# A four-layer graph network: the second layer's query from one premultiplied weight matrix

## What was changed

The product M1 = W_Q W_K^T / sqrt(512) is formed once in the preparation, and layer 1 makes its query in one step, x times M1. Ahead of the product the two turned weight matrices have the mean of each column of W_Q and W_K (over the input dimension) subtracted: the rows of x have mean zero after the layer norm, so this leaves x W unchanged. The means come from sums that ScalarE accumulates while it takes the turned weights from PSUM. Six matrices instead of seven are split and stored, and the loads that follow are one instead of two for layer 1. The order of maxima, row sums and splits in the preparation changes with it. Buffers and semaphores of the first query step go.

```diff
-        SPLIT_ORDER = (K1, M2, Q1, V1, V2, V3, V0)
-        split_at = [w16[:, :, :, :].rearrange("p h k n -> p h (k n)"),
-                    pT[:, :, :, :].rearrange("p r h n -> p (r h n)").rearrange("p (h n) -> p h n", h=2)]
-
-
-        SUM_AFTER_SPLIT = (1, 2, 3, 4, 5, 6)
+        SPLIT_ORDER = (M2, M1, V1, V2, V3, V0)
+        split_at = [pT[:, :, :, :].rearrange("p r h n -> p (r h n)").rearrange("p (h n) -> p h n", h=2),
+                    w16[:, :, :, :].rearrange("p h k n -> p h (k n)")]
+
+
+        SUM_AFTER_SPLIT = (0, 1, 2, 3, 4, 5)
...
-        M2_SLOT = WK1
-        final = [W0T, WV1, WV2T, W3, WQ1, WK1T, M2_SLOT]
+        M2_SLOT, WQ1T, M1_SLOT = WK1, WQ2, WK2
+        final = [W0T, WV1, WV2T, W3, M1_SLOT, M2_SLOT]
...
-        parts_in_m16 = [None, (Q1, K1), (M2,)]
+        parts_in_m16 = [None, (M1,), (M2,)]
...
+            turn_weights(WQ1)
             turn_weights(WV2)
             turn_weights(W0)
+            pe.wait_ge(centred, 2 * KD)
+            product(WQ1T, WK1T)
...
-                def first_query(t):
+                def query(t):
 
                     at_least(pe, me.q_lo, t)
-                    weigh(0, lambda xh, k: xT[:, xh, k, bass.ds(t * P, P)]).then_inc(me.q1_ready, 1)
-
-                def query(t, s):
-
-                    if l == 1:
-                        pe.wait_ge(me.q1_lo, t + 1)
-                        weigh(1, lambda xh, k: q1T[:, xh, k, :]).then_inc(me.q_ready, 1)
-                    else:
-                        at_least(pe, me.q_lo, t)
-                        weigh(0, lambda xh, k: xT[:, xh, k, bass.ds(t * P, P)]).then_inc(me.q_ready, 1)
+                    weigh(0, lambda xh, k: xT[:, xh, k, bass.ds(t * P, P)]).then_inc(me.q_ready, 1)
...
-                                    if c == 0 and l == 1:
-                                        first_query(t + 2)
                                     if c == 2:
-                                        query(t + 2, s)
+                                        query(t + 2)
...
-                    first_query(0) if l == 1 else query(0, 0)
+                    query(0)
                     project(TILES - 1, 1)
-                    if l == 1:
-                        query(0, 0)
                     for c in range(CHUNKS):
                         scores(0, 0, c)
-                        if c == 0 and l == 1:
-                            first_query(1)
                         if c == 2:
-                            query(1, 1)
+                            query(1)
...
+            def take_job(dst, factor=1.0, total=None):
                 act.wait_ge(job_done, job[0] + 1)
                 b = bank[job[0] % 8]
                 job[0] += 1
-                nc.scalar.activation(dst, b[:, 0:dst.shape[-1]], ACT.Copy, scale=factor).then_inc(job_taken, 1)
+                nc.scalar.activation(dst, b[:, 0:dst.shape[-1]], ACT.Copy, scale=factor, accum_out=total).then_inc(job_taken, 1)
 
             for o in range(KD):
-                take_job(slot3(WK1T)[:, o, :])
+                take_job(slot3(WK1T)[:, o, :], total=colsum[:, o:o + 1])
...
             sum_abs(0, 0)
+            for o in range(KD):
+                take_job(slot3(WQ1T)[:, o, :], total=colsum[:, KD + o:KD + o + 1])
             for i in (WV2T, W0T):
                 for o in range(KD):
                     take_job(slot3(i)[:, o, :])
+            for o in range(KD):
+                take_job(slot3(M1_SLOT)[:, o, :], RSQRT_D)
             sum_abs(1, 1)
             act.wait_ge(scales_set, 1)
             for n, which in enumerate(SPLIT_ORDER):
                 if n >= 2:
                     act.wait_ge(split_stored[n % 2], 16 * (n // 2))
-                if which in (V1, V3, Q1):
+                if which in (V1, V3):
...
-                            last = nc.scalar.activation(qT[:, s, 0, :, :], cols3(q_bank[:, :]), ACT.Copy, scale=Q1_SHIFT)
+                            last = nc.scalar.activation(qT[:, s, 0, :, :], cols3(q_bank[:, :]), ACT.Copy, scale=V_SHIFT)
                     last.then_inc(me.q_hi, 1)
-
-                def first_query_hi(t):
-                    act.wait_ge(me.q1_ready, t + 1)
-                    at_least(act, me.q_ready, t)
-                    nc.scalar.activation(q1T[:, 0, :, :], cols3(q_bank[:, :]), ACT.Copy, scale=V_SHIFT)\
-                        .then_inc(me.q1_hi, 1)
...
-            largest(K1, slot(WK1T))
-            for i, w in ((V2, WV2), (V0, W0), (Q1, WQ1), (V1, WV1), (V3, W3)):
+            def centre(i, first, taken):
+
+                dve.wait_ge(job_taken, taken)
+                step(nc.vector.tensor_scalar(colsum[:, first:first + KD], colsum[:, first:first + KD], 1.0 / D, None, ALU.mult))
+                for o in range(KD):
+                    nc.vector.tensor_scalar(slot3(i)[:, o, :], slot3(i)[:, o, :], colsum[:, first + o:first + o + 1], None,
+                                            ALU.subtract).then_inc(centred, 1)
+
+            centre(WK1T, 0, 4)
+            for i, w in ((V2, WV2), (V0, W0), (V1, WV1), (V3, W3)):
                 dve.wait_ge(w_in[w], 16)
                 largest(i, slot(w))
+            dve.wait_ge(job_taken, 10)
+            largest(M2, slot(M2_SLOT))
+            centre(WQ1T, KD, 14)
             for t in range(2):
                 sum_row(t, t)
-            dve.wait_ge(job_taken, 10)
-            largest(M2, slot(M2_SLOT))
-
-            step(largest(7, vq[:, 0:KD]))
-            nc.vector.tensor_scalar(amax[:, 7:8], amax[:, 7:8], 2.0 ** -9, None, ALU.mult).then_inc(bounds_set, 1)
+            dve.wait_ge(job_taken, 26)
+            largest(M1, slot(M1_SLOT))
+
+            step(largest(6, vq[:, 0:KD]))
+            nc.vector.tensor_scalar(amax[:, 6:7], amax[:, 6:7], 2.0 ** -9, None, ALU.mult).then_inc(bounds_set, 1)
             dve.wait_ge(bounds_all, 1)
-            step(nc.vector.tensor_tensor(bound[:, M2:M2 + 1], bound[:, M2:M2 + 1], bound[:, 7:8], ALU.max))
-            powers(bound, scale, inv, [W_TOP] * 6 + [M_TOP])
+            step(nc.vector.tensor_tensor(bound[:, M2:M2 + 1], bound[:, M2:M2 + 1], bound[:, 6:7], ALU.max))
+            powers(bound, scale, inv, [W_TOP] * 4 + [M_TOP] * 2)
 
             nc.vector.tensor_scalar(vq[:, 0:KD], vq[:, 0:KD], scale[:, M2:M2 + 1], 2.0 ** -9, ALU.mult, ALU.mult)\
                 .then_inc(scales_set, 1)
-            dve.wait_ge(job_taken, 18)
             for n, which in enumerate(SPLIT_ORDER):
...
+                        M = (None, M1, M2)[l]
+                        step(nc.vector.tensor_scalar(const[:, 0:1], inv[:, M:M + 1], 0.5, None, ALU.mult))
+                        if l == 2:
...
-                def first_query_lo(t):
-                    dve.wait_ge(me.q1_hi, t + 1)
-                    nc.vector.scalar_tensor_tensor(q1T[:, 1, :, :], cols3(q_bank[:, :]), V_SHIFT, q1T[:, 0, :, :],
-                                                   ALU.mult, ALU.subtract).then_inc(me.q1_lo, 1)
```

More of the change, by code:

```diff
@@ L48 @@
 X_BITS, W_TOP, M_TOP, P_BITS = 10, 14, 13, 14
-Q1_SHIFT = 2.0 ** -24
 V_SHIFT = 2.0 ** -(9 + X_BITS)
@@ L94, in graph_layers @@
 def graph_layers(nc, x, adj, w0, b0, wq1, wk1, wv1, wq2, bq2, wk2, bk2, wv2, bv2, w3, b3, out):
-    split_dram = nc.dram_tensor("split_weights", [7, P, 2 * KD * D], F16, kind="Internal").ap()
+    split_dram = nc.dram_tensor("split_weights", [6, P, 2 * KD * D], F16, kind="Internal").ap()
     turned_dram = nc.dram_tensor("turned_adjacency", [TILES, P, 2, NP], F16, kind="Internal").ap()
-    V0, V1, V2, V3, Q1, K1, M2 = range(7)
+    V0, V1, V2, V3, M1, M2 = range(6)
     LAYERS = range(4)
@@ L121, in graph_layers @@
         junk = m16[:, 1, :, :, :].rearrange("p h k n -> p (h k n)").bitcast(BF16)[:, 0:N]
-        q1T = sb("q1T", [P, 2, KD, P], F16)
+        colsum = sb("colsum", [P, 2 * KD])
         bias = sb("bias", [P, 3, D])
@@ L134, in graph_layers @@
         mhalf = sb("mhalf", [P, TILES])
-        amax = sb("amax", [P, 8])
-        bound = sb("bound", [P, 8])
+        amax = sb("amax", [P, 7])
+        bound = sb("bound", [P, 7])
         scale = sb("scale", [P, 8])
@@ L218, in graph_layers @@
         dve_step = sem("dve_step")
+        centred = sem("centred")
         scales_set = sem("scales_set")
@@ L271, in __init__ @@
                     self.tail_copied = named("tail_copied")
-                if l == 1:
-                        self.q1_ready = named("q1_ready")
-                        self.q1_hi = named("q1_hi")
-                        self.q1_lo = named("q1_lo")
                 if l == 0:
@@ L405, in _ @@
                             else:
-                                sp.wait_ge(L[1].q1_ready, TILES)
+                                sp.wait_ge(L[1].q_ready, TILES)
                             sp.dma_start(m16[:, i, :, :, :].rearrange("p h k n -> p (h k n)"), split_dram[part])\
@@ L688, in _ @@
             job = [0]
-            def take_job(dst, factor=1.0):
+            def take_job(dst, factor=1.0, total=None):
                 act.wait_ge(job_done, job[0] + 1)
@@ L797, in rows @@
```

(44 more changed lines are left out.)

## What the kernel has to compute

```python
x = _layernorm(x + _L0_gnn_ref(x, adj, W0, b0))     # a_norm @ x @ W0.T + b0
# layer 1
HQ = x @ W_Q
HK = x @ W_K
scores = (HQ @ HK.T) * adj / sqrt(512)
attn = softmax(scores, axis=1)
x = _layernorm(x + attn @ (x @ W_V))
# layer 2: q = x @ Wq.T + bq, k = x @ Wk.T + bk, softmax(q @ k.T / sqrt(512) + 2 * adj) @ v
x = _layernorm(x + _L2_gnn_ref(x, adj, adj, ...))
x = _layernorm(x + _L3_gnn_ref(x, adj, deg, W3, b3))
```

## Baseline

| what | value |
|---|---|
| median of three runs | 2565.52 us (2562.15 to 2568.03) |
| span of the profiled execution | 2557.7 us, 40054 instructions |
| TensorE (PE) busy in the span | 2462.1 us, 96% |
| VectorE (DVE), ScalarE (ACT) busy | 1263.6 us, 606.0 us |
| PE busy, 0 to 96.17 us (preparation), granted clock | 32.30 us, 0.74 |
| PE busy, 610 to 970 us (layer 1) | 358.58 us, 1.00 |
| PE busy, 970 to 1330 us (layer 1) | 360.00 us, 1.00 |
| PE busy, 1385 to 2110 us (mostly layer 2) | 724.34 us, 1.00 |

### Its profile

The page is one execution under the profiler, slowest core; times in us unless marked ns, Lnnn a source line. Parts: engine busy times, 40 slices in busy tenths (PEclk is TensorE's granted clock), DMA queues, the critical chain, the costliest instruction groups (busy, mean ns, idle before and its releaser), DMA issues.

```text
span 2557.7 us, 40054 instructions
## 1 busy us (share of the span) xinstructions
PE 2462.1 (96%) x14956; PEld 1356.7 (53%) x14956; DVE 1263.6 (49%) x2269; ACT 606.0 (24%) x950; POOL 114.1 (4%) x194
## 2 busy tenths in 40 slices
PE   5479999999999999999999999999999999999998
PEld 3235555555655556555565555555555555544443
DVE  5967666653443444434444455555555555423323
ACT  3763222222222221222222322222222222300000
POOL 0110000010000000000000100000000000200000
PEclk8689999999999999999999999999999999999999
DMA  9854555530111111111111011111111111023332
GB/s 351 303 211 155 173 175 175 177 134 17 35 32 44 43 43 34 35 40 43 43 31 61 17 35 42 35 41 43 43 43 43 43 43 37 20 73 133 120 120 93
DMA packets 74207, 216.14 MB, mean 85 GB/s; under 512 B 6842, under 2 KB 40634, under 8 KB 67058
## 3 DMA queue, kind: packets, MB, share of 16 engines
q1 hardware_dynamic: 73294, 209.17, 24.4%
q0 software_dynamic: 864, 6.29, 0.6%
HBM read 171.88 MB, written 43.56 MB: 84 GB/s over the span
## 4 chain that ended last, share of the span: by engine, by line
PE 80%; issue 13%; DVE 4%; DMA 2%; ACT 1%; POOL 0%; SPq 0%; POOLq 0%; DVEq 0%
PE bank L593 35%; PE bank L629 24%; PE bank L603 7%; PE bank L572 6%; PE bank L554 6%; DMA arow<-in_adj 2%; DVE deg L879 1%; PE bank L540 1%; PE bank L505 1%; DMA v<-in_L_gnn_Wk 1%; DVE v L984 0%; DVE xmax L919 0%; ACT m L705 0%; DVE w L910 0%; DVE pT L910 0%
## 5 line engine op out<-in xcount | busy, mean ns | idle before, releaser
L593 PE MATMUL bank<-v,pT 128*128 128x512 f16 x4224 | 965.8, 380 | 3.3 <-DVE v L984 1.8
L593 PEld LDWEIGHTS bank<-v,pT 128*128 128x128 f16 x4224 | 413.6, 98 | 433.0 <-issue 2.8
L629 PE MATMUL bank<-xT,qT 128*128 128x512 f16 (+1 forms) x3168 | 634.5, 354 | 1.9 <-DVE qT L1025 1.4
L629 PEld LDWEIGHTS bank<-xT,qT 128*128 128x128 f16 x3168 | 292.2, 98 | 289.8 <-DVE qT L1025 1.6
L593 PE MATMUL bank<-v,arow 128*128 128x512 f16 x1408 | 304.1, 379 | 0.0
L1001 DVE SCALAR_TENSOR_TENSOR pT<-bank,pT 128x512 f16<-128x512 f32 (+1 forms) x264 | 169.9, 644 | 223.8 <-ACT pT L763 223.8
L763 ACT ACTIVATE pT<-bank 128x512 f16<-128x512 f32 (+1 forms) x264 | 148.4, 562 | 554.9 <-PE bank L572 554.9
L554 PE MATMUL bank<-w,xT 128*128 128x512 f16 x1056 | 243.9, 381 | 9.5 <-DVE xT L972 9.3
L572 PE MATMUL bank<-ident,arow 128*128 128x128 f32 x1452 | 223.8, 273 | 9.6 <-DVE pT L1001 9.1
L593 PEld LDWEIGHTS bank<-v,arow 128*128 128x128 f16 x1408 | 137.8, 98 | 166.1
L572 PEld LDWEIGHTS bank<-ident,arow 128*128 128x128 f32 x1452 | 180.5, 141 | 78.5 <-DVE pT L1001 9.6
(11 more groups left out here) (130 smaller groups left out, 1348.0 us busy)
## 6 DMA issues: line engine op xcount, KB each, us to landing
arow<-in_adj SPq DMA_DIRECT2D x63, 768.0 KB, 4.2
arow<-in_adj SPq DMA_DIRECT2D x63, 586.0 KB, 3.8
arow<-turned_adjacency SPq DMA_DIRECT2D x22, 1408.0 KB, 6.2
arow<-in_adj SPq DMA_DIRECT2D x21, 1354.0 KB, 6.6
turned_adjacency<-pT SPq DMA_DIRECT2D x110, 256.0 KB, 2.5
xrow<-in_x SPq DMA_DIRECT2D x1, 5376.0 KB
out_x<-xrow SPq DMA_DIRECT2D x21, 256.0 KB
split_weights<-w POOLq DMA_DIRECT2D x3, 1024.0 KB, 4.2
```

The lines of the kernel that those rows point to most:

```text
L593: last = nc.tensor.matmul(out_bank[s][:, :], left, v16[:, k, vh, :], start=(k == 0 and ph + vh == 0), stop=(k == TILES - 1))
L629: last = nc.tensor.matmul(score_bank[c % 3][:, 0:w], qT[:, s, qh, k, :], xT[:, xh, k, 512 * c:512 * c + w], start=(n == 0), stop=(n == 3 * ...
```

## Forecast, written ahead of the run

TensorE was taken to bound the second layer and VectorE to set the preparation's time. The sum was 2565.5 - 60.4 + 18 = 2523 us, with a range of 2515 to 2532.

## Measured

New time over old: 0.9821, so faster.

| | before | after |
|---|---|---|
| median of the four runs | 2565.51 us (2562.15 to 2568.03) | 2518.04 us (2514.18 to 2522.46) |
| ratio, 95% interval | 1 | 0.9821 (0.9808 to 0.9834) |
| span of the traced execution | 2557.7 us | 2520.3 us |

The change takes 47.5 us off; the interval of the ratio, times 2565.51, is 42.6 to 49.3 us. The traced execution of after measured 2522.46 us, the slowest of its four, so the two spans differ by 37.4 us only.

A forecast was written before the change was run, and what follows sets the result against it.

The forecast's parts named there:

- The saving: Second layer: one query step of 2.68 us less for each of 22 row tiles, plus the 1.42 us hand-over: 60.4 us less.
- No new wait behind the shorter tile: Second layer: TensorE meets no new wait, as the third layer with one query per tile is busy 724.34 of 725 us.
- The strongest way to the other side: Second layer: maximum, exponentials and transposes become exposed, TensorE waits for what it saved, giving 2584 us; chance of slower 0.025.
- The cost: Preparation: scales wait for the new product, first VectorE split 20.3 us later, one split less; grows by about 18 us.
- Two terms inside the cost: Preparation: transposes from 41.58 and centring let the product start near 49.5; the product takes 15.64 us, ending near 65.
- One split of 2.35 us falls away: Preparation: one VectorE split less, 2.35 us, set against the first split starting 20.3 us later.
- VectorE sets the pace of the splits: Preparation: VectorE sets the time, beginning the splits at 52.70 and busy until TensorE's next work at 96.17.
- The first adjacency pass only moves: Behind the preparation: the pass should only move, since no more than two tiles can be loaded ahead.

The follow-up runs named there:

- the second trace: The changed kernel run once more with no edit, for another traced execution; it took 2518.57 us, beside the changed kernel's median of 2518.04 us.

## Review

### Why the prediction was right

The change saves because TensorE, which has no idle time in the second of the four layers (layer 1 of the code), makes one query multiplication of 48 matmuls less for each of 22 row tiles. That stage is 60.5 us shorter. Some of it, 13 us by the medians, is given back in the preparation, where the scales of all weights now wait for a new float32 product. The kernel went from 2565.51 to 2518.04 us, 47.5 us less (42.6 to 49.3); forecast were 2523 us and a range of 2515 to 2532, so both terms have the right sign and mechanism, and the 5 us between the two lie on the side of a cost put too high.

- **The saving, forecast at 60.4 us, is right.** It was 22 x 2.68 us for the query step left out, read from one steady tile, plus 1.42 us for a hand-over before the first scores. From the first query to the next layer's first projection the traces have 781.54 us before and 721.00 after, 60.54 us less. With the single step in place and the product left out (W_Q itself loaded where the product would be), that stretch is 720.99 us, and the kernel took 2500.24 us beside 2564.11, 63.9 us less in all (56.7 to 66.7).
- **No new wait behind the shorter tile: right.** The strongest way to the other side was that TensorE would wait for other engines for all that it saved, which would have given 2584 us. PE is busy for 721.00 of the 721.00 us. The layer that already ran with one query per tile had shown this, busy for 724.34 of 725 us with heavier VectorE work.
- **The cost, forecast at 18 us in the preparation, has the right mechanism and was probably put too high.** The forecast was a first VectorE split 20.3 us later, less 2.35 us for a split that falls away. The medians of before and after leave 60.5 - 47.5 = 13.0 us for the cost, with an interval of 11 to 18 us, so the forecast stands at its edge. With the turned weights, the centring and the product added to the kernel before, and the query still in two steps, the kernel took 2582.28 us beside 2564.11, 18.2 us more (14.4 to 23.1). That kernel still splits seven matrices, so its 18.2 us stand against the 20.3 and not against the 18. The two halves, -63.9 and +18.2, make -45.7 us, inside the 42.6 to 49.3. The traces alone say little here: the first query of after comes 23.1 us later in one pair and 17.6 us later in the other.
- **Two terms inside the cost were too large.** The product was given the 15.64 us of an equally large one in the trace of before; it took 13.92 to 14.00 us in every kernel that has it. The equally large one is no steady price: in eight traces it took from 13.97 to 16.95 us. The way from the first transpose of the turned query weights to the product was put at 7.9 us (41.58 to 49.5) and took 7.15 and 7.07 us. The last piece, from the end of the product to the first split, was put at 7.8 us and took 7.7. From the first of these transposes, so that what an execution lost ahead of them falls out, the first split comes after 28.79 and 28.80 us in the two traces of after, and after 11.12 and 11.11 us in those of before (there other weights are turned at this place). The delay is thus 17.7 us in both pairs, where the forecast had 20.3; 18.2 us with the new work added alone fit it. From the first split to the first transposes of x, after is 1.7 and 2.4 us quicker than before, 41.81 against 43.47 and 44.21, which leaves a cost of 15 to 16 us, an estimate from these rows.
- **That the first trace agrees to 0.1 us is luck.** The first split was forecast at 73 and came at 73.10, though the product was 1.7 us shorter than forecast: that execution had lost time before it, and its product started at 51.46 instead of the forecast 49.5. In the second trace the product started at 48.10 and the first split came at 69.83.
- **"One split of 2.35 us falls away" held in the change only because VectorE had waited already.** From the first split to the end of the last it needed 96.12 - 52.70 = 43.4 us before and 114.85 - 73.10 = 41.8 us after, 1.7 us less. In the kernel without the product, where the splits begin as early as before, the row sum that moved behind the first split waited 3.17 us for its adjacency tile, and the first transposes of x came at 95.94, no earlier than in the two traces of before (96.17 and 94.69).
- **VectorE sets the pace of the splits: mostly right.** With 8.79 us of its work moved into its wait for the product the kernel took 2511.69 us instead of 2518.04, 6.4 us less. The rest went to a wait for ScalarE, which waited for an adjacency tile and then for a store. The order of the first row sums, in contrast, is worth nothing that the runs show: put back to their old place, 2518.05 us.
- **"The first adjacency pass only moves" is not settled.** From the first transposes of x to the first query the two traces of before have 515.9 and 519.0 us, those of after 520.3 and 519.7 us, and that with the product added to the kernel before 521.4 us. The two traces of before differ by 3 us there, more than half of the whole spread.

A rule for the matmul's price could have been had without the trace. The Trainium skill, "TensorE: Matmul & The Clock Gate", section "Back-to-back issue gap", gives N/2.4 + 2.5 ns for a single matmul at full clock, 55.8 ns at 128 columns; 48 of them make 2.68 us, and the trace agrees, with 2.68 us from 713.89 to 716.57 in the kernel before. The same section gives about 81 ns for each matmul in a stream where every one has its own weight load. By that the saving would have been 22 x 48 x 81 ns = 85.5 us, an estimate; the streams here are of that kind and the measured 60.54 us decide against it.

### What to carry to other kernels

Where an engine is busy for the whole of a stage and a neighbouring stage already runs in the shape that the change would give, the saving can be read from one tile and multiplied. Price the work that a premultiplication adds by the chain that it lengthens, from its last input to the first use of its result, and not by its busy time; here a product of 14 us, with what leads up to it, cost 18.2 us when it was added alone, as everything behind one set of scales waited for it. Take the price of an instruction from more than one trace where it stands at the head of the kernel. And take two traces before reading a difference of a few microseconds from two spans: one pair here said 37.4 us, another 42.9, the medians 47.5.

### What the runs showed of the hardware

- TensorE came back to its work slowly after 49.5 us without any: in the first trace of after the granted clock was 0.50 of full speed, 1.2 GHz, from 114.91 to 119.00 us and 0.51 from 114.91 to 123.40, and the first twelve matmuls with 512 columns took 5.12 us, where later ones take 2.75. The row of the window, in after, and the two groups from PE's timeline:

```profile
114.91:119.00 4.09, 2.51 (x10) 1.84 (x11) 4.09 (x4) 2.77 (x3) 1.23 (x2) 0.50 0.34 132
```

```profile
118.45 5.12 PE L553 MATMUL bank<-w,xT 128*128 128x512 f16 x12 [1.58 <-DVE xT L955]
...
123.85 2.75 PE L553 MATMUL bank<-w,xT 128*128 128x512 f16 x12
```

  The Trainium skill, "TensorE: Matmul & The Clock Gate", section "What's actually happening", says that the throttled state is the default and that activity releases it; the trace agrees, with 0.50 behind the idle time and 1.00 through the whole of layer 1.
- The granted clock also fell with no idle time of TensorE ahead of it. In the trace of before it reads 0.50 from 42.20 to 45.20 us, in the first of after from 42.60 to 47.76, while TensorE was busy throughout; ahead of that it had done the small float32 multiplications with one column each, 40 as the trace counts them. That these are the reason was not tested.
- The same instructions at the head of the kernel were not equally fast from one execution to the next. The first float32 product took 13.97 us in two of the eight traces, 15.64 to 15.91 in five and 16.95 in one, each time after 1.76 to 1.89 us of idleness, and the group of 32 small multiplications behind it 3.63 or about 4.24 us. In the first trace of after the product's weight loads came 0.86 us apart up to 23.5 us and 0.43 us apart from 24.3 us on, while the granted clock read 1.00 all along. Through the chain of scales this made most of the 3.3 us between the first splits of the two traces of after (73.10 and 69.83). Which executions are met this way was not found out.
